# First sums of step 0 by column halves, and a new order of the last chunk of a gated graph network

**Profile.** One profiled execution on the slowest core, in us unless ns is written; L12 is line 12 of the kernel. 1 busy time (PEld: TensorE's weight loads), 2 busy tenths in 40 slices (PEclk: granted clock), 3 DMA queues, 4 the chain that ended last, 5 costly groups with the idle time before them and its releaser, 6 DMA issues.

```text
span 1086.6 us, 13208 instructions
## 1 busy us (share of the span) xinstructions
PE 1066.1 (98%) x5431; PEld 526.0 (48%) x5431; DVE 661.1 (61%) x1003; ACT 381.6 (35%) x576; POOL 114.6 (11%) x107
## 2 busy tenths in 40 slices
PE   8799999999999999999999999999999999999997
PEld 6454444444444444444444454444444444444466
DVE  6898977687477228724732863373277337416687
ACT  4957323134232223322322333222233223223344
POOL 0319090000030000000000000000000000400000
PEclk9899999999999999999999999999999999999999
DMA  9930000000000000000000000000000021000002
GB/s 337 356 122 1 1 1 1 1 1 1 1 1 1 1 1 1 1 1 1 1 1 1 1 1 1 1 1 1 1 1 1 1 81 41 1 1 1 1 1 79
DMA packets 9675, 28.24 MB, mean 26 GB/s; under 512 B 776, under 2 KB 4752, under 8 KB 7568
## 3 DMA queue, kind: packets, MB, share of 16 engines
q1 hardware_dynamic: 9616, 27.40, 7.0%
HBM read 25.30 MB, written 2.10 MB: 25 GB/s over the span
## 4 chain that ended last, share of the span: by engine, by line
PE 91%; DVE 4%; ACT 2%; SPq 1%; DMA 1%; issue 1%; DVEq 0%; ACTq 0%
PE psum L1726 40%; PE psum L1708 36%; PE psum L1619 10%; PE psum L1811 1%; DMA work<-adj_dram 1%; SPq L380 1%; PE psum L1864 1%; PE psum L1605 1%; DVE psum L1195 0%; PE psum L1851 0%; ACT Xv L500 0%; DVE psum L1194 0%; DVE stats L1308 0%; PE psum L2012 0%; DVE Xv L1527 0%
## 5 line engine op out<-in xcount | busy, mean ns | idle before, releaser
L1726 PE MATMUL psum<-work,W 128*128 128x512 f16 x2160 | 469.4, 379 | 0.0
L1726 PEld LDWEIGHTS psum<-work,W 128*128 128x128 f16 x2160 | 211.4, 98 | 253.2
L1708 PE MATMUL psum<-Xv,Lp 128*128 128x512 fp8e4 x896 | 197.0, 379 | 0.0
L1708 PE MATMUL psum<-Xu,Lp 128*128 128x512 fp8e4 x896 | 196.6, 379 | 0.0
L1708 PEld LDWEIGHTS psum<-Xu,Lp 128*128 128x128 f16 x896 | 87.7, 98 | 104.8
L1708 PEld LDWEIGHTS psum<-Xv,Lp 128*128 128x128 f16 x896 | 87.7, 98 | 103.5
L641 ACT ACTIVATE psum<-psum,biases,inv 128x512 f32<-128x512 f32 x80 | 60.0, 750 | 211.2 <-DVE psum L1195 211.2
L1178 DVE SCALAR_TENSOR_TENSOR work<-work,u_scale 128x512 f16<-128x512 f32 x48 | 36.4, 758 | 130.4 <-ACT work L618 130.4
L1194 DVE SCALAR_TENSOR_TENSOR psum<-work,c_gate,psum 128x512 f32<-128x512 f16 x120 | 89.8, 749 | 26.9 <-PE psum L1726 25.7
L465 POOL TENSOR_TENSOR work<-work 128x512 f32<-128x512 f32 x16 | 20.8, 1300 | 703.7 <-ACT work L587 703.7
L1195 DVE SCALAR_TENSOR_TENSOR psum<-work,c_gate,psum 128x512 f32<-128x512 f16 x120 | 90.7, 756 | 4.2
(11 more groups left out here) (180 smaller groups left out, 900.5 us busy)
## 6 DMA issues: line engine op xcount, KB each, us to landing
work<-adj_dram SPq DMA_DIRECT2D x16, 1024.0 KB, 7.2
Xv<-x_dram SPq DMA_DIRECT2D x8, 256.0 KB, 7.8
Xv<-x_dram SPq DMA_DIRECT2D x4, 512.0 KB, 8.4
out_dram<-Xv SPq DMA_DIRECT2D x8, 256.0 KB, 2.0
Xu<-L_gnn_r_W_dram SPq DMA_DIRECT2D x1, 768.0 KB, 6.9
Xu<-L_gnn_z_W_dram SPq DMA_DIRECT2D x1, 768.0 KB, 8.8
Xu<-L_gnn_h_W_dram SPq DMA_DIRECT2D x1, 768.0 KB, 10.3
Xu<-L_gnn_o_W_dram SPq DMA_DIRECT2D x2, 256.0 KB, 3.2
```

Of the source, the lines that this page charges most:

```text
L1708: last = mm(bank[SET_BANKS[d][b]], Lp[:, part, piece, i, :], moving(d, p, right, i), start=(fresh and i == 0 and part == HI), stop=(i == H ...
L1726: last = mm(b, W16[:, wp, q, k, m * P:(m + 1) * P], src, start=(first and i == 0 and j == 0), stop=(final and i == len(kts) - 1 and j == 2))
```

**Old kernel.**

| what | before |
|---|---|
| median of three runs | 1087.49 us (1086.95 to 1087.97) |
| the profiled execution, its own time | 1088.6 us |
| its span in the trace | 1086.6 us |
| TensorE busy | 1066.1 us, 98% of the span |
| VectorE busy | 661.1 us, 61% |
| ScalarE busy | 381.6 us, 35% |
| TensorE's part of the chain that ended last | 91% |
| mean granted TensorE clock | 0.993 of full speed |

**Reference program.**

```python
def layernorm(x): return (x - mean(x)) / sqrt(var(x) + 1e-5)      # over the last axis
h = maximum(layernorm(x), 0)                                     # x: 2048 x 256, adj: 2048 x 2048 of 0 and 1
state = h
for _ in range(5):
    a_in  = adj   @ (state @ in_W.T  + in_b)
    a_out = adj.T @ (state @ out_W.T + out_b)
    a = concatenate([a_in, a_out, state], -1)
    r = sigmoid(a @ r_W.T + r_b)
    z = sigmoid(a @ z_W.T + z_b)
    h_hat = tanh(concatenate([a_in, a_out, r * state], -1) @ h_W.T + h_b)
    state = (1 - z) * state + z * h_hat
x = x + tanh(state @ o1_W.T + o1_b) @ o2_W.T + o2_b
h = maximum(layernorm(x), 0)
s = where(sum(adj, 1) > 0, adj @ h[:, 0], 0)
return x + maximum(h @ w_self.T + s[:, None] * sum(w_neigh, 1), 0)
```

**Patch.** At the start, groups 0 and 1 of step 0 are summed by halves of their columns: both groups' first 256 columns, then the three transposes of the gates' own weights, then both groups' last 256 columns. The first half waits for two transposed adjacency tiles, the second for four. Two transposes of x move ahead of the groups into banks 4 and 5, and 48 matmuls on a matrix of ones follow them. VectorE copies the first two adjacency tiles and takes the low parts before the weight scale; ScalarE takes the high parts of the second feature half one cast earlier. The other transposes, the degree sums and the pieces built by VectorE get new places. In the last chunk, both hidden layers 0 and 1 follow the first gate sum and output layers 0 and 1 the second; their residual, their statistics and the first inverse root are done among the chunk's gates. The remaining head is reordered: two halves of `split_h2` move behind the first output blocks, and the second neighbour sum moves ahead of the third `turn_h2`. The core of the diff:

```diff
--- before.py
+++ after.py
...
-TURN_ADJ_AT = {(0, 8): 4, (0, 22): 5, (1, 2): 6, (1, 12): 7, (1, 24): 8, (2, 2): 9, (2, 14): 10, (2, 26): 11,
-               (3, 6): 12, (3, 18): 13, (3, 28): 14, (4, 0): 15}
-TURN_X_AT = {(1, 18): 0, (1, 30): 1, (2, 8): 2, (2, 20): 3, (3, 0): 4, (3, 12): 5, (3, 24): 6, (4, 6): 7}
-SPREAD_AT = {(8, 16): (0, 1), (9, 0): (2, 3), (9, 16): (4, 5), (10, 0): (6, 7)}
-DEG_TOP_AT = (7, 20)
+TURN_ADJ_AT = {(0, 16): 2, (1, 20): 3, (0, 36): 4, (0, 50): 5, (1, 34): 6, (1, 46): 7, (2, 8): 8, (2, 18): 9,
+               (2, 30): 10, (3, 10): 11, (3, 24): 12, (4, 4): 13, (4, 14): 14, (4, 24): 15}
+TURN_X_AT = {(2, 12): 2, (2, 24): 3, (3, 2): 4, (3, 14): 5, (3, 28): 6, (4, 8): 7}
+SPREAD_AT = {(8, 24): (0, 1), (9, 8): (2, 3), (9, 24): (4, 5), (10, 8): (6, 7)}
+DEG_TOP_AT = (8, 8)
...
-X_BANKS = [2, 3]
-TH_BANKS = [(0, 1), (2, 3), (6, 7), (0, 1)]
+X_BANKS = [4, 5, 2, 3, 2, 3, 2, 3]
+WARM_ON = 48
+TH_BANKS = [(0, 1), (2, 3), (6, 7), (4, 5)]
 OUT_BANKS = [0, 1, 2, 3, 6, 7, 4, 5]
 OWN_BANKS = [6, 7, 4, 5]
-H2_BANKS = [(0, 1), (2, 4), (5, 0), (1, 2)]
+H2_BANKS = [(0, 1), (2, 0), (1, 2), (0, 3)]
...
                 switch_on(K, 0)
                 split_rs(K, 0)
                 if final:
-                    split_final(1)
                     hidden_on(0)
+                    hidden_on(1)
+                    split_final(2)
...
                 switch_on(K, 1)
                 split_rs(K, 1)
-                if final:
-                    hidden_on(1)
-                elif K == HEADS_AT:
+                if K == HEADS_AT:
                     split_final(0)
...
                 switch_on(K, 2)
+                if K == HEADS_AT:
+                    split_final(1)
                 if first_half:
...
                 switch_on(K, 3)
                 if final:
-                    split_final(2)
+                    normalise(0)
                 else:
                     split_state(K + 1)
...
                 switch_on(K, 4)
+                if final:
+                    normalise(1)
                 switch_on(K, 5)
...
             first_left(2)
             cast(2)
+            first_left(1)
+            first_left(3)
             cast(3)
             park_combined(2)
-            first_left(1)
-            first_left(3)
             cast(4)
+            cast(5)
+            cast(6)
+            cast(7)
             own_weights(0)
-            cast(5)
             own_weights(1)
-            cast(6)
             own_weights(2)
-            cast(7)
             park_sum(0)
             cast(8)
...
             def turned_h2(c):
...
-            normalise(0)
-            normalise(1)
+            hidden_on(2)
+            split_final(CHUNKS - 1)
             turned_h2(0)
+            hidden_on(3)
             act.wait_ge(wsum_summed, 1)
             nc.scalar.activation(wsum_all, bank[3][:, 0:D], ACT.Copy).then_inc(wsum_ready, 1)
             turned_h2(1)
...
             normalise0(3)
+            take_adj(0)
+            take_adj(1)
+            first_low(0)
+            first_low(2)
             dve.wait_ge(w_top_spread, 1)
...
                                     ALU.mult, ALU.add).then_inc(sigma_ready, 1)
-            take_adj(0)
-            first_low(0)
-            take_adj(1)
-            first_low(2)
+            first_state(0)
+            first_state(1)
+            first_low(1)
+            first_low(3)
             take_adj(2)
             take_adj(3)
-            first_low(1)
-            first_low(3)
             dve.wait_ge(sigma_ready, 1)
             dve.wait_ge(b_all_loaded, 16 * 2)
             dve.wait_ge(wc_parked, 3)
             bias_term(0)
             take_adj(4)
+            take_adj(5)
+            take_adj(6)
+            take_adj(7)
             low_own(0)
-            take_adj(5)
             low_own(1)
-            take_adj(6)
             low_own(2)
-            take_adj(7)
             bias_term(1)
-            first_state(0)
             take_adj(8)
+            first_state(2)
             bias_term(2)
-            first_state(1)
             take_adj(9)
-            first_state(2)
+            first_state(3)
             take_adj(10)
             low_combined(0)
-            first_state(3)
+            first_state(4)
             take_adj(11)
-            first_state(4)
+            first_state(5)
             take_adj(12)
             low_combined(1)
-            first_state(5)
+            first_state(6)
             take_adj(13)
-            first_state(6)
+            first_state(7)
             take_adj(14)
             low_combined(2)
             take_adj(15)
-            first_state(7)
...
                 split_rs(K, 0)
                 if final:
-                    split_final(1)
+                    split_final(2)
                 add_degrees(K, 1)
...
                 if K == HEADS_AT:
                     split_final(0)
+                elif final:
+                    first_layer(0)
+                    first_layer(1)
                 add_degrees(K, 2)
                 if first_half:
...
                 keep_part(K, 0)
+                if K == HEADS_AT:
+                    split_final(1)
+                elif final:
+                    norms(0)
                 if first_half:
                     if t == 0:
...
                 keep_part(K, 1)
                 if final:
-                    split_final(2)
                     add_degrees(K, 4)
-                    first_layer_taken(0)
                 else:
...
-            build(5)
+            build(4)
             split_uv0(6)
-            build(5)
+            build(2)
             split_uv0(7)
...
             for i in range(12, 16):
-                build(3)
+                build(4)
                 split_uv0(i)
             chunk(2)
...
-            first_layer_stats(0)
+            split_column(0)
             split_final(CHUNKS - 1)
-            first_layer(1)
-            norms(0)
-            split_column(0)
             first_layer(2)
+            split_h2(0)
             first_layer(3)
-            split_h2(0)
             norms(1)
             split_column(1)
             split_h2(1)
-            split_h2(2)
             nc.vector.tensor_scalar(deg_col[:, :], deg_col[:, :], 0.0, 1.0 / HEAD_SCALE, ALU.is_gt, ALU.mult)
             dve.wait_ge(s_summed, 1)
-            link(nc.vector.tensor_reduce(s_col[:, :], bank[3][:, 0:2 * TILES].rearrange("p (t s) -> p t s", s=2),
-                                         AX.X, ALU.add))
+            nc.vector.tensor_reduce(s_col[:, :], bank[3][:, 0:2 * TILES].rearrange("p (t s) -> p t s", s=2),
+                                    AX.X, ALU.add).then_inc(s_taken, 1)
+            dve.wait_ge(s_taken, 1)
             link(nc.vector.tensor_tensor(s_col[:, :], s_col[:, :], deg_col[:, :], ALU.mult))
...
                 if b == 0:
+                    split_h2(2)
+                elif b == 1:
                     split_h2(3)
...
             def turn_own_w(q):
-                pe.wait_ge(wc_parked, 2 if q == 0 else 3)
+                pe.wait_ge(wc_parked, 3)
+                if q == 0:
+                    pe.wait_ge(state_first, 1)
                 for k in range(FT):
                     for m in range(FT):
...
-                if i >= 2:
+                if i < 2:
+                    pe.wait_ge(wc_parked, 2)
+                elif i < 4:
+                    pe.wait_ge(own_w_split, 3)
+                else:
                     pe.wait_ge(state_first, i - 1)
-                else:
-                    pe.wait_ge(own_w_split, 3)
                 for j in range(4):
-                    last = nc.tensor.transpose(bank[X_BANKS[i % 2]][:, j * P:(j + 1) * P],
...
                 pe.wait_ge(adj_cast, i + 1)
                 if i >= 3:
                     pe.wait_ge(adj_t_ready, i - 2)
+                elif i == 2:
+                    pe.wait_ge(state_first, 2)
...
-            def group0(g, first, final):
+            def group0(g, i, half=None):
                 p, d, q, f = GROUPS0[g]
-                b = GROUP0_BANKS[g]
-                for i in range(first, final):
-                    j, t, part = i // 16, i // 2 % 8, i % 2
-                    if g < 2 and i % 16 == 0:
-                        pe.wait_ge(first_split, ((1, 2), (3, 4))[g][j])
-                    left = (L11 if j == 0 else L12) if f == 0 else (L21 if j == 0 else L22)
-                    last = mm(bank[b], Lp[:, part, left, t, :], moving(d, p, 2 * q + j, t),
-                              start=(i == 0), stop=(i == 31))
-                if final == 32:
+                j, t, part = i // 16, i // 2 % 8, i % 2
+                cols = slice(0, CHUNK) if half is None else slice(half * 256, half * 256 + 256)
+                left = (L11 if j == 0 else L12) if f == 0 else (L21 if j == 0 else L22)
+                last = mm(bank[GROUP0_BANKS[g]][:, cols], Lp[:, part, left, t, :], moving(d, p, 2 * q + j, t)[:, cols],
+                          start=(i == 0), stop=(i == 31))
```

(110 more changed lines are left out.)

**Forecast.** TensorE was taken to set the time, by when it starts, its clock and its work. A gain of 3.8 us at the start and 0.7 at the end made 4.5 us: 1083.0 us, range 1080.5 to 1086.3.

**Effect.** About level: a run takes 0.34% more time than it did.

The changed kernel is slower: 1092.15 us (median of six runs, 1091.19 to 1092.62) against 1088.00 us, a ratio of 1.0034 with a 95% interval of 1.0021 to 1.0047. The forecast was 1083.0 us, range 1080.5 to 1086.3. The kernel before, 1087.49 us in its first three runs, is at 1088.00 over six.

The account below looks back on a forecast made before the run.

Parts of the forecast that it names:

- The start: First groups of sums: 4.9 us earlier, 1.7 from full clock, less 1.5 and 1.3, a gain of 3.8 us.
- The groups were forecast to start at 32.4: TensorE at the start: the first half of the group sums starts near 32.4 us instead of 37.31.
- the wait for tile 2's bank: Halfway through the first half-group, tile 2's transpose waits for two x transposes to leave its bank: 1.5 us lost.
- later groups should keep: After the first groups: the 3.8 us gain lasts, as the copies come just in time for group 2.
- Output layer 2 now waits about 2 us for its tanh: End of the kernel, TensorE: output layer 2 is held about 2 us until its tanh is ready.
- the first two output layers leave the tail: End of the kernel: these layers leave the tail, helping VectorE's last stream start perhaps 2 us earlier.
- The closing stream: VectorE's last work, ending the kernel: starts perhaps 2 us earlier but takes in a second split of 1.28 us.
- The end: Everything after the last product: little moves, net gain 0.7 us.
- The rival named in the forecast: 128 half-width matmuls at half clock cost some 6 us, further waits the rest: about 1090 us; chance of slower 0.07.

**Why the prediction was wrong.**

The main cause of the slower time is VectorE's queue in the last chunk. The change puts the residuals, the statistics and the inverse root of the first two node chunks between the gates there. With the root and the normalisations that follow from it moved behind the last update (and the first transpose of their rows behind hidden layer 3), the kernel takes 1087.33 us and not 1092.15: TensorE's wait for a tanh falls from 4.21 to 1.64 us, and its clock does not fall behind it. With the third transpose and its split also back ahead of the closing stream of VectorE, which ends the kernel, it takes 1085.90, as much as with the whole end of the change undone (1085.82). The start of the change is a gain and stayed one.

- **The start, forecast as 3.8 us.** Right in kind, somewhat large: alone it made the kernel 2.4 us faster (1085.82 against 1088.25), and its trace comes out of the last product 3.3 us earlier. The groups were forecast to start at 32.4 and started at 32.32; the wait for tile 2's bank, forecast as 1.5, was 1.15; the clock was full (granted 1.00) from the first half-width matmul. In the trace of the changed kernel the lead was still about 3.7 us at 77 us, an estimate from counting matmuls of 0.216 us, and 3.0 at 100 us. What was missed lies in between: TensorE stands idle for 0.39 us ahead of group 6, for ScalarE's copy of a sum, which the forecast's "later groups should keep" left out.
- **"Output layer 2 now waits about 2 us for its tanh."** This is the step that failed, and with it the closing stream that should have started earlier. The wait is 4.21 us. The forecast puts no price on the residuals, statistics and root that the change adds to VectorE between the gates. It also says that the first two output layers leave the tail; only the second does, since the first stood among the gates already, and that second one was what covered the tanh. In the trace gates 2 and 3 were taken up 2.6 and 4.3 us after their sums, since they stand in VectorE's line behind that work: the statistics end at 1029.96 and the root at 1035.66, and the gate's addition starts right there. The last tanh, and the hidden layer's behind it, inherit the lag. The Trainium skill says the same in "PSUM — Partial Sum Buffer", section "Engine vs sequencer instructions": the queues of ScalarE and VectorE are strictly first in, first out. This case's trace agrees, with the addition starting at 1035.57 while its sum was there from about 1031.3. With the root moved away the wait was 1.64 us, about the 2 us of the forecast: the root is the 2.6 us between.
- **What the wait does to the clock, not in the forecast.** The forecast knew that idle time costs the clock at the start, and did not ask it at the end. After the 4.21 us the granted clock was at 0.52, and the next 16 matmuls took 6.66 us. With 76 matmuls on ones in the gap they took 3.73, and the kernel 1089.31 us: the clock is 2.8 us of the loss. After an idle time of 1.64 us, with the root moved, the clock stayed full. The Trainium skill, in "TensorE: Matmul & The Clock Gate", section "HAM oscillation — how this bites in real kernels", describes idle gaps that put the engine back to half clock; by that rule, the traces agree on both the long gap and the short one.
- **The closing stream, forecast to start 2 us earlier, on top of the start's gain, and to grow by 1.28.** It starts 1.18 us later than before; with the 3.0 us that the start had gained, that is 4.2 us lost where 2 were to be won. The two points above make most of it, and a second fall of the clock behind the first neighbour sum 1.6 us more (24 matmuls in 4.36 us and not 2.78). The stream grows by 2.7: the split of 1.28 and a wait of 1.60 us for the own term. With the split back ahead of the neighbour sum and the third transpose too, the stream is 12.9 us long and the kernel takes 1089.54 us; about 1.1 us of that came from a better clock ahead of the edited part in the trace. With the transpose alone moved back it takes 1091.23, which is not clear of noise.
- **The end, forecast as a gain of 0.7 us in all.** It was a loss of 6.3 us (1092.15 less 1085.82). The rival named in the forecast (the half-width sums at half clock, 1090 us) came near the measured time for a wrong reason: those matmuls ran at full clock, 0.114 us each. Its 6 us do not come out of the rows either: 128 of them at half clock throughout would cost some 14 us more (0.11 each), so it assumes without saying so that the clock rises midway.
- **What stays open.** Behind the neighbour sums the clock falls again in all kernels, by different amounts, and no run takes that fall away by itself. The two moves that take the loss back sum to 1 us more than they give together; that is within noise, and it is also the size of the better clock that one of the two traces happened to have. Two rivals for the gap itself were not tried: output layer 1 left behind hidden layer 2 with all else as changed, and the tanh of hidden layer 2 ahead of the last gate's on ScalarE. Hidden layer 2's sum was complete near 1041.7 and its tanh began at 1044.52, so the order of ScalarE's queue may hold part of the 4.21 us.

**What to carry to other kernels.**

Work put "among" an engine's other work on a serial path was not free here, though VectorE was busy for only 61% of the span: compute when each later link of the path will be taken up, engine by engine, and not whether the engine has idle time on average. Before work is moved forward, look at what it covered: output layer 1 used to run while output layer 2's tanh was made. A new idle time of TensorE is to be priced twice, as the wait and as the clock behind it, and matmuls on ones that nobody reads are a quick test of the second.

**What the runs showed of the hardware that was not expected.**

- The idle time of 4.21 us brought the granted clock to its lower level (0.52 over the next 5 us); 1.64 us, and 1.62 and twice 0.81 us in the kernel with both moves, did not (1.00).
- After 128 matmuls with two moving columns each (3.35 us, busy throughout by the profile) the clock fell in four of the eight traces: the next 24 matmuls of 128x256 took 4.36 us in the changed kernel (granted clock 0.66 over 1065 to 1070 us) and 2.78 in the kernel before, in the one with its start alone changed and in both with the root moved. Where the gap was filled and the clock was full up to 1060, they still took 4.44. So a busy row was no proof here that the clock holds. What decides it was not isolated.
